# Cross attention on one Trainium2 core: the order of scores, value products and transposes in a group, and the row maxima first on VectorE

**Trace summary.** The page is one execution under the profiler, slowest core; times in us unless marked ns, Lnnn a source line. Parts: engine busy times, 40 slices in busy tenths (PEclk is TensorE's granted clock), DMA queues, the critical chain, the costliest instruction groups (busy, mean ns, idle before and its releaser), DMA issues. The chain is left out here.

```text
span 1944.9 us, 36496 instructions
## 1 busy us (share of the span) xinstructions
PE 1665.6 (86%) x12363; PEld 1176.6 (60%) x12393; DVE 1447.9 (74%) x3499; ACT 1049.7 (54%) x2760; POOL 858.4 (44%) x1241
## 2 busy tenths in 40 slices
PE   6888887489999967766999999999999999998565
PEld 3666667477777746643566666666666666666432
DVE  3777766745545569966888888888888888886586
ACT  3777761132222213335776667666666676675486
POOL 2444444100000014458555565565566556551187
PEclk9999996689999979888999999999999999999755
DMA  7100000000000000000000000000000000000000
GB/s 209 43 2 2 2 2 1 1 1 1 1 1 1 1 1 1 1 1 1 1 1 2 1 1 2 1 1 2 1 2 1 2 1 1 2 1 1 1 23 23
DMA packets 25898, 16.57 MB, mean 9 GB/s; under 512 B 4489, under 2 KB 25073, under 8 KB 25586
## 3 DMA queue, kind: packets, MB, share of 16 engines
q1 hardware_dynamic: 25714, 14.23, 2.7%
HBM read 12.13 MB, written 2.10 MB: 7 GB/s over the span
## 5 line engine op out<-in xcount | busy, mean ns | idle before, releaser
L1387 ACT ACTIVATE e_prob<-psum,e_neg_max 128x256 f32<-128x256 f32 x512 | 235.8, 473 | 286.4 <-DVE e_neg_max L1291 286.4
L1220 POOL TENSOR_TENSOR e_rs<-e_ssm,minus_half 128x8 f32<-128x8 f32 x192 | 320.5, 1669 | 16.0
L840 ACT ACTIVATE c_gate<-psum 128x512 f32<-128x512 f32 x112 | 67.0, 598 | 226.4 <-PE psum L850 226.4
L1291 DVE TENSOR_REDUCE e_neg_max<-psum 128x2 f32<-128x512 f32 x256 | 164.2, 683 | 33.1 <-PE psum L1473 33.1
L1218 POOL TENSOR_SCALAR e_ssm<-e_ss 128x8 f32<-128x8 f32 x192 | 47.1, 245 | 290.1 <-DVE e_ss L1280 290.1
L1274 DVE TENSOR_SCALAR e_prob<-e_prob,e_rden 128x256 f32<-128x256 f32 x512 | 167.9, 391 | 4.5
L1456 PE MATMUL psum<-ident,e_prob 128*128 128x128 f32 x1024 | 156.7, 276 | 12.4 <-ACT e_probT L1394 6.3
L1504 PEld LDWEIGHTS psum<-ident,e_qk 128*128 128x128 f32 x768 | 95.7, 142 | 116.2 <-issue 89.7
L1280 DVE TENSOR_REDUCE e_ss<-e_sq 128x8 f32<-128x512 f32 x192 | 129.6, 676 | 46.1 <-ACT e_sq L1368 42.0
L1456 PEld LDWEIGHTS psum<-ident,e_prob 128*128 128x128 f32 x1024 | 115.9, 141 | 66.9 <-issue 45.2
L371 ACT ACTIVATE a_prob<-psum,a_neg_max 128x128 f32<-128x128 f32 x512 | 142.0, 429 | 12.4 <-DVE a_neg_max L307 12.4
(11 more groups left out here) (259 smaller groups left out, 4002.2 us busy)
## 6 DMA issues: line engine op xcount, KB each, us to landing
ctx_tok<-in_ctx SPq DMA_DIRECT2D x4, 512.0 KB, 7.9
out_dram<-f_xo SPq DMA_DIRECT2D x32, 64.0 KB, 1.5
x_tok<-in_x SPq DMA_DIRECT2D x4, 448.0 KB, 6.6
wkv<-in_L_xattn_Wkv SPq DMA_DIRECT2D x1, 1024.0 KB, 6.4
expert_of<-in_c_expert_of SPq DMA_DIRECT2D x1, 704.0 KB, 5.9
wg<-in_L_ffn_w_gate SPq DMA_DIRECT2D x1, 704.0 KB, 5.3
wu<-in_L_ffn_w_up SPq DMA_DIRECT2D x1, 704.0 KB, 6.4
wd<-in_L_ffn_w_down SPq DMA_DIRECT2D x1, 704.0 KB, 6.2
```

Source lines behind the costliest of these rows:

```text
L1220: nc.gpsimd.tensor_tensor(rs[:, c], ssm[:, c], K.half[:, 0:8], ALU.pow).then_inc(rs_s, 1)
L1291: nc.vector.tensor_reduce(neg_max[:, b4, h0:h0 + 3:2], score[odd][:].rearrange("q (h k) -> q h k", h=2), AX, ALU.max, negate=True).then_in ...
L1387: last = nc.scalar.activation(prob[:, b4, h], score[odd][:, 256 * n:256 * n + 256], ACT.Exp, bias=neg_max[:, b4, h:h + 1], accum_out=den[: ...
```

**Timings so far.**

| what | before |
|---|---|
| median of 3 runs | 1943.37 us (1943.32 to 1945.84) |
| the profiled execution, its own time | 1946.69 us |
| its span | 1944.9 us |
| TensorE matmul busy | 1665.6 us (86%) |
| VectorE busy | 1447.9 us (74%) |
| ScalarE busy | 1049.7 us (54%) |
| GpSimd busy | 858.4 us (44%) |

**Computes.**

```
xn = layernorm(context); ln = layernorm(x)          # 128 x 128 each, for one sequence
q = ln @ Wq                                         # 16 heads of 64
k, v = concat([xn @ Wkv, ln @ Wkv])                 # 256 keys: 128 of the context, 128 of x
sim = rmsnorm(q) * scale @ rmsnorm(k).T             # masked
out = (softmax(sim) @ v) @ Wout + bout
x = layernorm(x + out)
```

**Change tried.** Three things move. On TensorE the transposes of probabilities of a step stand behind the scores and the value products of that step instead of ahead of them. On VectorE the maxima come first in an even step, then the copy of transposed probabilities; the sums of squares come after both. The scores of step 0 wait for five of the six chunks; the sixth is waited for at step 4, where the first scores use it. No instruction is added or removed, but for one wait.

```diff
 # VectorE
                 for s in range(8):
+                    if s % 2 == 0 and live(i4, NB):
+                        for odd in range(2):
+                            wait(dve, s_p, i4 * 8 + (s + odd + 1))
+                            h0 = 2 * s + odd
+                            nc.vector.tensor_reduce(neg_max[:, b4, h0:h0 + 3:2], ..., AX, ALU.max, negate=True).then_inc(mx, 1)
+                    if s % 2 == 0 and live(i5, NB):
+                        wait(dve, pT_p, i5 * 8 + (s + 1))
+                        wait(dve, pv_p, i5 * 8 + (s - 3))
+                        nc.vector.tensor_copy(probT[:, s % 4], pT_b[:]...).then_inc(pT_d, 1)
                     if s % 2 and live(i4, NB):
...
                         nc.vector.tensor_reduce(ss[:, c], sq[:, c % 2]..., AX, ALU.add).then_inc(ss_s, 1)
-                    if s % 2 == 0 and live(i5, NB):
-                        (the copy into probT)
-                    if s % 2 == 0 and live(i4, NB):
-                        (the two maxima)
 # TensorE
                 for s in range(8):
-                    if live(i5, NB):
-                        (waits and the four transposes of probabilities)
                     if s % 2 == 0 and live(i4, NB):
                         if s == 0:
-                            wait(pe, tq_d, i4 * len(TQ_DVE) + len(TQ_DVE))
-                            wait(pe, tq_a, i4 * len(TQ_ACT) + len(TQ_ACT))
+                            wait(pe, tq_d, i4 * len(TQ_DVE) + 3)
+                            wait(pe, tq_a, i4 * len(TQ_ACT) + 2)
+                        if s == 4:
+                            wait(pe, tq_a, i4 * len(TQ_ACT) + 3)
                         wait(pe, ex, i4 * 8 + s)
...
                             values(i, b, (s - 2) % 8)
                             values(i, b, (s - 1) % 8)
+                    if live(i5, NB):
+                        wait(pe, pn_s, i5 * 4 + (s // 2 + 1))
+                        if s % 2:
+                            wait(pe, pT_d, i5 * 4 + (s + 1) // 2)
+                        else:
+                            wait(pe, pT_a, i5 * 4 + s // 2)
+                        for n in range(4):
+                            last = nc.tensor.transpose(pT_b[:, 128 * n:128 * n + 128], ..., K.ident[:])
+                        last.then_inc(pT_p, 1)
                     c = QK_AT.get(s)
```

More of the change, by code:

```diff
@@ L1267, in body @@
                 for s in range(8):
+                    if s % 2 == 0 and live(i4, NB):
+                        for odd in range(2):
+                            wait(dve, s_p, i4 * 8 + (s + odd + 1))
+                            h0 = 2 * s + odd
+                            nc.vector.tensor_reduce(neg_max[:, b4, h0:h0 + 3:2],
+                                                    score[odd][:].rearrange("q (h k) -> q h k", h=2),
+                                                    AX, ALU.max, negate=True).then_inc(mx, 1)
+                    if s % 2 == 0 and live(i5, NB):
+                        wait(dve, pT_p, i5 * 8 + (s + 1))
+                        wait(dve, pv_p, i5 * 8 + (s - 3))
+                        nc.vector.tensor_copy(probT[:, s % 4], pT_b[:].rearrange("k (n q) -> k n q", n=4)
+                                              ).then_inc(pT_d, 1)
                     if s % 2 and live(i4, NB):
@@ L1482, in body @@
                             values(i, b, (s - 1) % 8)
+                    if live(i5, NB):
[5 more added lines that the diff above has]
+                        for n in range(4):
+                            last = nc.tensor.transpose(pT_b[:, 128 * n:128 * n + 128],
+                                                       prob[:, b5, 2 * s + n // 2, S * (n % 2):S * (n % 2) + S], K.ident[:])
+                        last.then_inc(pT_p, 1)
                     c = QK_AT.get(s)
```

**After the run.** Faster: a run takes 2.5% less time than it did.

The changed kernel takes 1893.19 us (median of 4 runs, 1890.92 to 1896.61) against 1943.34 (4 runs beside it): a ratio of 0.9746, 95% interval 0.9734 to 0.9758. Its profiled execution took 1892.81 us with a span of 1891.0, 53.9 less than before. Forecast were 1895 us and 1886 to 1930.

A forecast was written before the change was run, and what follows sets the result against it. TensorE's waits and VectorE's loop were taken to bound the turn: 1.73 us less over 25 turns gives 43, plus 5 in the first turns and net 0 in the last, 48 us: 1895 us, range 1886 to 1930.

The forecast's parts named there:

- The turn: One of 25 equal turns between output projections: forecast to fall from 28.83 us to 27.1.
- TensorE's own work: TensorE's time in one turn with its standstills of 2.00 us taken out: 26.83 us.
- VectorE's loop: Step 0's mask row, VectorE's work to step 6's copy, TensorE to the next mask row: 26.85 or 27.64 us.
- the collision: GpSimd's scaling of chunk 1 slows VectorE's probabilities in step 3, 1.93 us for 1.14; forecast to go, staying given 0.27.
- wait ahead of chunk 1: TensorE, before chunk 1's transposes, waits for VectorE's later copy of chunk 0: a new cost of 0.2 us.
- short waits at step 7: TensorE, ahead of the transposes of steps 5 and 7: short waits said to be left, no size given.
- The waits of 0.28, 0.21 and 0.20 us: TensorE, ahead of the transposes of steps 2, 4 and 6: covered by scores and value products, gain 0.69 us.
- 0.41 for the five chunks: TensorE, step 0 ahead of the mask row: the wait for ScalarE's copy of chunk 5 goes, 0.41 us.
- 0.90 for the maxima: TensorE, between step 5's two v projections: the wait goes as step 4's maxima can start 1.17 us sooner, 0.90 us.
- the five waits: TensorE's overlong places in a turn: 0.41, 0.28, 0.21, 0.90 and 0.20 us, together 2.00.
- First turns: Turns with scores before the 25 equal ones: chunk 5's wait of 2.05 us goes, 5 us gained together.
- Last turns: Turns after the 25: some 3 us gained with projections, 3.4 lost in the last block, net 0.

The follow-up runs named there:

- the last run: Changed kernel with step 0's sum of squares ahead of the maxima, idle GpSimd addition in chunk 1, and last block's transposes ahead of value products: 1880.99 us, ratio 0.9682.
- the same kernel without the collision: Kernel before, with GpSimd's residual bias moved from the turn's end to between chunks 0 and 1: 1924.73 us, ratio 0.9912.
- With six chunks: Changed kernel, but the scores of step 0 wait for all six chunks as before: 1907.06 us, ratio 0.9807.

**Why the prediction was right, and where it was not.**

**The turn.** Forecast 27.1, measured 27.10; that it fits so closely is luck. TensorE's own work was put at 26.83. In the changed kernel TensorE waits 0.40 us of a turn (0.30 and 0.10), which leaves 26.70, and the last run's 26.77, with 0.10 of wait in it, leaves 26.67. So the work was put some 0.13 too high, and the waits, 0.27 in the forecast, too low by as much. VectorE's loop was 26.85 without the collision and 27.64 with it by the prediction's sum; only the second was tested, at 27.55.

**VectorE's new order in step 0**, in us after the mask row: first maximum 1.48 forecast, 1.47 measured; idle ahead of the copy 0.35, 0.33; copy of chunk 0 at 4.85, 4.89; wait ahead of chunk 1 0.2, 0.30; idle ahead of the maxima about 2, 2.29; short waits at step 7, 0.10, as said, but none at step 5.

**The collision goes**: yes. For chunk 5 the working held: small operation held (0.61 us), product at 7.02 (6.95 forecast), probabilities through at 6.90 (6.8). For chunk 1 it was another instruction: the small operation ran free in 0.24 us, and the root was held by the scaling (2.23 us at 1331.83 instead of some 1.66). The Trainium skill, "SBUF — State Buffer", section Who interferes with whom, says that an operation of VectorE with two inputs in SBUF contends with a GpSimd instruction that reads SBUF, and that issue order decides who blocks; the traces agree in the scaling that began 0.13 us ahead of this root, and in the 1.54 us of the scaling that began 0.05 behind a product.

**The step that failed** is the split of TensorE's waits: "The waits of 0.28, 0.21 and 0.20 us end before the scores, and the products now cover them ... Gain 0.69", 0.41 for the five chunks, and 0.90 for the maxima. The transposes alone, forecast as a gain of their own, cost 2.98 us a turn; beside the maxima and five chunks they give 0.09. The maxima alone take four of the five waits and the collision, 1.65 us. The 0.28 does not go at all: in its place stands the wait ahead of chunk 1, which the prediction counted as a cost of its own. And the 0.90, which it laid to the sums of squares and the copy ahead of the maxima, falls by 0.80 when only the collision is taken out. The prediction named the releaser of each wait; for the 0.41, 0.21 and 0.20 it did not ask what had made that releaser late, which was the exponentials of steps 2, 4 and 6, and for the largest it named one of two causes. Its sum came out because the other four waits did go, whichever part took them.

**First turns**: 5 forecast, 5.96 measured, 3.57 of it up to the mask row of the second turn with scores (57.39 us after the stage's first transposes, for 60.96), where 2.05 were forecast. The five chunks do that, in company of the maxima. **Last turns**: net 0 forecast, 2.68 gained. The block without scores lost 2.13 (13.04 to 15.17 us), for 3.4 forecast; the two turns with projections gained 1.87 (0.57 and 1.30) for some 3; the two behind them gained 0.30 and 2.63, which the prediction had not counted.

**The sum**: 48 us forecast for the stage, 52.07 measured in the profiled executions (53.9 less 1.85 of other stages), of which the last turns are 2.68. The medians differ by 50.15; the profiled execution of the kernel before lay 3.3 us above its median, so the last 2 us are not told apart.

**What to carry to other kernels.**

Follow a wait one step further than its releaser: a copy that is late because its queue waited for something else is not fixed by reordering who waits for it. Several waits can have one root, and one wait can have two, so that either cure takes it and their gains do not add up. On engines that work in lockstep turns, moving 0.4 us of a side engine's work shifts which instructions of it and of VectorE meet, so cost such a move by where each of its products lands in the turn, and not by its length. A part of a change that costs much alone (here the transposes, 2.98 us a turn) can be a small gain in company (0.09).

**What the runs showed of the hardware.**

A product of GpSimd (128x512, 1.04 us alone) that begins 0.09, 0.20 or 0.74 us after the start of VectorE's four 128x256 scalings (1.14 us) costs the group 0.79 us each time; one that begins 1.00 us after it, in the last 0.14, costs nothing. One that began 0.66 us ahead of a group and ran on into it cost 0.17 (five chunks alone, 1.31 us at 1322.88). GpSimd's root (128x8) does not slow the probabilities beside it: at 1325.72 in the changed kernel it runs 1.78 us while VectorE's group at 1326.32 takes 1.14. The Trainium skill, "SBUF — State Buffer", section Who interferes with whom, says that whoever issues first keeps the shared pair of ports for the whole instruction. Here the measurement differs, and for this small operation the measurement decides.

A wait of TensorE can cost more than its length: behind 2.67 us ahead of a mask row the eight scores ran at the lower clock, 2.08 us for 1.13. The length of the wait alone does not decide it. Behind 2.05 us the clock stayed in the kernel before (scores of 1.13 us at 921.79, granted clock 1.00) and fell in the same kernel without the collision (scores of 1.61 us at 918.59, a mean of 0.83 from 918 to 928). With six chunks 1.79 us in the turn after took it down once more (scores of 1.83 us at 950.57, a mean of 0.83 from 950 to 960). What decides is not shown.

With the maxima alone it fell behind 2.23 us (a mean of 0.85 from 920 to 930). That is a part, and not the whole, of why the first turns of that kernel are longer than before, 115.09 for 113.81, though its turns are shorter: of these 1.28 us, 1.13 are there when the mask row behind that wait comes (62.09 us after the stage's first transposes, for 60.96). The step behind it takes 7.41 us for 5.71, and the steps after give 1.55 back.
